# A decoder layer on 8 cores: residual copies on ScalarE, causal patterns in 32x32 tiles, another load and issue order

**Profile.** How to read it: one execution, slowest core, us unless ns; L and a number is a source line. 1 busy time by engine, 2 the same in 40 slices (tenths; PEclk the granted TensorE clock), 3 DMA queues, 4 the chain that set the end, 5 groups by cost and what they waited for, 6 DMA issues and landing times.

```text
span 69.9 us, 1612 instructions; the slowest of 8 cores (68.2 to 69.9 us)
## 1 busy us (share of the span) xinstructions
PE 56.6 (81%) x646; PEld 42.2 (60%) x646; DVE 43.0 (61%) x110; ACT 21.8 (31%) x46; POOL 14.8 (21%) x38
## 2 busy tenths in 40 slices
PE   3996999999279998696985994963999999999600
PEld 1342989786058756574853764642798779988300
DVE  4635449706609985379968499955488773534530
ACT  2802242357310223800037400059703620190000
POOL 5932000000794007600034000034000060003030
PEclk9999999999999999999999999999999999999996
DMA  0958950049994000000000000000000000000102
GB/s 0 244 85 214 328 186 14 1 158 407 410 395 167 23 0 5 0 0 0 0 0 9 0 0 0 0 9 0 0 0 0 0 0 0 0 9 0 68 7 75
DMA packets 2822, 4.92 MB, mean 70 GB/s; under 512 B 768, under 2 KB 1408, under 8 KB 2816
## 3 DMA queue, kind: packets, MB, share of 16 engines
q1 hardware_dynamic: 2672, 4.83, 21.7%
q10 hardware_dynamic: 144, 0.01, 0.2%
HBM read 4.57 MB, written 0.26 MB: 69 GB/s over the span
## 4 chain that ended last, share of the span: by engine, by line
PE 37%; DVE 19%; DMA 17%; SPq 7%; POOL 6%; issue 5%; ACT 4%; POOLq 1%; DVEq 1%
DMA row_bc<-in_rows 17%; SPq L190 7%; DVE nm L476 6%; PE GA L782 6%; PE GA L895 5%; DVE rec L482 5%; PE GB L663 3%; ACT e L344 3%; PE GA L950 3%; PE GB L788 2%; PE GA L669 2%; POOL rs_r L221 2%; PE GA L663 2%; PE S L764 2%; DVE x L434 2%
## 5 line engine op out<-in xcount | busy, mean ns | idle before, releaser
L476 DVE TENSOR_REDUCE nm<-S 128x16 bf16<-128x2048 f32 x4 | 9.1, 2286 | 1.0 <-PE S L723 0.9
L482 DVE RECIPROCAL rec<-GA 128x256 f32<-128x256 f32 x4 | 7.0, 1757 | 3.8 <-PE GA L782 3.8
L339 ACT ACTIVATE nmt<-GB 128x128 bf16<-128x128 bf16 x4 | 1.1, 280 | 15.0 <-PE GB L751 15.0
L686 PE MATMUL S<-warm_bf 128*128 128x512 bf16 x12 | 4.1, 516 | 1.1 <-DVE warm_bf L593 1.1
L344 ACT ACTIVATE e<-S,key_bias 128x1024 f32<-128x1024 f32 x4 | 4.2, 1111 | 1.5 <-PE S L773 1.5
L221 POOL TENSOR_TENSOR rs_b<-mv_b,neg_half 128x1 f32<-128x1 f32 x2 | 1.1, 548 | 16.6 <-DVE mv_b L431 16.6
L344 ACT ACTIVATE e<-S 128x1024 f32<-128x1024 f32 x4 | 3.9, 1022 | 1.8 <-PE S L773 1.8
L895 PE MATMUL GA<-t,wdn 128*128 128x128 f32 x32 | 4.1, 277 | 0.0
L895 PEld LDWEIGHTS GA<-t,wdn 128*128 128x128 f32 x32 | 4.0, 192 | 0.1
L247 POOL TENSOR_TENSOR v_a<-v_a,row_bc 128x256 f32<-128x256 f32 x2 | 1.4, 724 | 10.7 <-DMA row_bc<-in_rows 10.7
L782 PE MATMUL GA<-e,den_a 128*32 128x256 f32 x32 | 2.1, 385 | 1.8 <-POOL e L253 1.8
(11 more groups left out here) (164 smaller groups left out, 131.0 us busy)
## 6 DMA issues: line engine op xcount, KB each, us to landing
wb<-in_wb SPq DMA_DIRECT2D x2, 512.0 KB, 10.7
wa<-in_wa SPq DMA_DIRECT2D x3, 256.0 KB, 5.5
wdn<-in_wdn SPq DMA_DIRECT2D x1, 584.0 KB, 10.1
wup<-in_wup SPq DMA_DIRECT2D x1, 512.0 KB, 9.1
row_bc<-in_rows SPq DMA_DIRECT2D x1, 384.0 KB, 11.8
x_in<-in_x SPq DMA_DIRECT2D x2, 128.0 KB, 3.1
c_t<-in_ctx SPq DMA_DIRECT2D x1, 256.0 KB, 5.9
wo_a<-in_wo_a SPq DMA_DIRECT2D x1, 256.0 KB, 11.5
```

The costliest lines, as they stand in the source:

```text
L476: v.tensor_reduce(nm[b][:, :, 0:HP], S[:, :, :, :, :].rearrange("p r c a k -> p r (c a) k"), op=ALU.max, axis=AX.X, negate=True).then_inc( ...
L482: v.reciprocal(rec[b][:, :], GA[b][:, 0:HALF]).then_inc(rec_ok[b], 1)
L686: mm(bank(r).rearrange("p (n k) -> p n k", k=P), warm_bf[:, :], warm_bf[:, :].unsqueeze(1).to_broadcast([P, 4, P]), start=True, stop=True)
```

**Timings so far.**

| | us |
|---|---|
| median of 3 runs (lowest, highest) | 72.64 (71.41, 74.38) |
| the profiled execution's own time | 72.19 |
| its span, slowest core | 69.9 |
| spans of the eight cores | 68.2 to 69.9 |
| TensorE busy | 56.6 (81%) |
| VectorE busy | 43.0 (61%) |
| ScalarE busy | 21.8 (31%) |
| GpSimd busy | 14.8 (21%) |
| granted TensorE clock, over the cores | 0.986 to 1.000 |

**Reference program.**

```python
x = _layernorm(x + self_attention(x))       # ln, q, k, v with biases, 16 heads of 16, causal, softmax, Wo, bo
x = _layernorm(x + cross_attention(x, ctx)) # rmsnorm, memory mask, softmax, nan -> 0, wo; times sigmoid(x @ wg.T)
x = _layernorm(x + ffn(x))                  # 8 experts, top 2, gelu, biases bd and bu; shared expert, bs_d, bs_u
# x, ctx: (16, 128, 256) float32; mask: (16, 128) bool
#   scores = where(causal, q k / 4, -inf);  attn = where(mask, q k / 4, -inf)
#   out = sum over experts(gelu(x wd + bd) * combine) wu + combine @ bu + gelu(x ws_d + bs_d) ws_u + bs_u
```

**Modification.**

- The residuals of the first attention and of the expert layer are copied into the PSUM bank by ScalarE, and the matmuls accumulate on them. The bias row `bs_u` is now a row of `wsu`, met by a row of ones in `hs`.
- The patterns for the first layer's scores, in all four banks, and for batch 1's rough products are laid by sixteen 32x32 matmuls. Their operands are regrouped by matmuls at the start and copied out by ScalarE. The zeroing on GpSimd is gone.
- The residual of the second sum, `x1`, is made by GpSimd from `xr` and two numbers for each row, instead of by VectorE from PSUM.
- The masks are loaded as rows, by four small loads that ScalarE issues, and turned to columns by TensorE. The bias rows are loaded ahead of the context.
- `queries_b` moves from VectorE to ScalarE, and the order of the work changes on all engines.

```diff
-            load(mask_u8[:, :, :].rearrange("p b k -> p (b k)"), mask_rows_in.to_broadcast([P, NB * P]), mask_ld)
-            load(maskc_u8[:, :], mask_cols_in, mask_ld)
             load(wa[:, 2], wa_in[:, 2], wv_ld)
+            load(row_bc[:, :, :].rearrange("p a n -> p (a n)"), rows_in.to_broadcast([P, 2 * D]), rows_ld)
             load(c_t[:, :, :, :], ctx_in, c_ld)
             load(wb[:, 2:4], wb_in[:, 2:4], wkv_ld)
             load(wo_a[:, :, :], wo_a_in, woa_ld)
-            load(row_bc[:, :, :].rearrange("p a n -> p (a n)"), rows_in.to_broadcast([P, 3 * D]), rows_ld)
...
@@ gpsimd
+            def rstd_a(b):
+                pool.wait_ge(ver_ok[b], 1)
+                gp.tensor_tensor(rs_r[b][:, :], mv_r[b][:, 1:2], neg_half[:, 0:1], ALU.pow).then_inc(rsr_ok[b], 1)
+                gp.tensor_scalar(var_a[b][:, :], mv_r[b][:, 1:2], EPS_LN - EPS_R, None, ALU.add).then_inc(rsa_ok[b], 1)
+                pool.wait_ge(rsr_ok[b], 1)
+                gp.tensor_tensor(sd_r[b][:, :], mv_r[b][:, 1:2], rs_r[b][:, :], ALU.mult)
+                pool.wait_ge(rsa_ok[b], 1)
+                gp.tensor_tensor(rs_a[b][:, :], var_a[b][:, :], neg_half[:, 0:1], ALU.pow).then_inc(rsa_ok[b], 1)
+            def norm_a(b):
+                gp.tensor_scalar(x1[b][:, :], xr[b][:, :], sd_r[b][:, 0:1], rs_a[b][:, 0:1], ALU.mult, ALU.mult).then_inc(x1_ok[b], 1)
-            def residual_c(b):
-                gp.tensor_tensor(x2_b[b][:, :], x2[b][:, :], row_bc[:, 1, :], ALU.add).then_inc(x2b_ok[b], 1)
-            def drop_later_keys(b):
-                gp.affine_select(out=weights, in_=weights, compare_op=ALU.is_ge, fill=0.0, base=0, pattern=[[0, HJ], [1, P]],
...
@@ scalar
+            for r in range(NR):
+                act.dma_start(mask_u8[32 * r:32 * r + NB, :], mask_in).then_inc(mask_ld, 16)
...
+            act.wait_ge(four_mm, 1)
+            ac.activation(later_4[:, :, :].rearrange("p i k -> p (i k)"), GA[1][:, :], ACT.Copy).then_inc(four_sb, 1)
+            ac.activation(causal_4[:, :, :].rearrange("p i k -> p (i k)"), GB[1][:, :], ACT.Copy).then_inc(four_sb, 1)
...
+            def residual_a(b):
+                act.wait_ge(xbo_ok[b], 1)
+                act.wait_ge(rec_ok[b], 1)
+                ac.activation(GA[b][:, 0:D], x_bo[b][:, :], ACT.Copy).then_inc(res_ok[b], 1)
+            def residual_c(b):
+                act.wait_ge(x2_ok[b], 1)
+                act.wait_ge((h_ok[0], e_ok[1])[b], (1, job(1, NJ - 1))[b])
+                ac.activation(up_bank(b), x2[b][:, :], ACT.Copy).then_inc(res_ok[b], 1)
+            def queries_b(b):
+                act.wait_ge(qb_mm[b], 1)
+                for a in range(2):
+                    last = ac.activation(q_b[b][:, :, a, :], chunks(GB[b][:, 0:HALF]), ACT.Copy, scale=parity[:, a:a + 1])
+                last.then_inc(qb_sb[b], 1)
...
@@ vector
-            attended(0, 0)
             maxima(0, 1)
+            attended(0, 0)
             statistics_a(0)
             norm_a(0)
             normed_b(0)
-            queries_b(0)
             attended(0, 1)
             maxima(1, 0)
...
             add_b(1)
+            weighted(0)
             norm_b(1)
-            weighted(0)
@@ tensor
+            def in_tiles(pattern):
+                for i in range(NR):
+                    for r in range(NR):
+                        g = slice(32 * r, 32 * r + 32)
+                        mm(S[32 * i:32 * i + 32, r, :, :, :].rearrange("p c a k -> p (c a) k"), identb[g, g],
+                           pattern[g, i, :].unsqueeze(1).to_broadcast([32, 4, P]), start=True, stop=False,
+                           skip_group_check=True)
...
             def scores(n, b):
-                masked = (2, 3) if n == 0 else ()
-                for r in masked:
-                    mm(every_head(r), identb[:, :], later[:, :].unsqueeze(1).to_broadcast([P, 4, P]), start=True,
-                       stop=False, skip_group_check=True)
+                if n == 0:
+                    if b == 0:
+                        pe.wait_ge(four_sb, 1)
+                    in_tiles(later_4)
...
+            pe.wait_ge(ident_ok, 2)
+            patterns()
+            turn_x(0)
             causal_a(0)
-            pe.wait_ge(ident_ok, 2)
-            turn_x(0)
...
             causal_a(1)
+            maxima_a(1)
             attend_a(0)
             key_b(1)
-            maxima_a(1)
-            value_b(1)
-            residual_a(0)
-            out_a(0)
             turn_maxima(0, 1)
             scores(0, 1)
+            value_b(1)
+            out_a(0)
+            attend_a(1)
             turn_xr(0)
+            masked_b(0)
             query_b(0)
-            attend_a(1)
-            masked_b(0)
+            gate_b(0)
             maxima_b(0)
-            residual_a(1)
-            gate_b(0)
             out_a(1)
...
             down(0, (0, 1))
+            down(0, (2, 3))
+            out_b(1)
             shared_down(0)
-            out_b(1)
-            down(0, (2, 3))
+            turn_comb(0)
             spread(0)
-            turn_comb(0)
-            residual_c(0)
             up_shared(0)
...
-            residual_c(1)
             up_shared(1)
```

More of the change, by code:

```diff
@@ L69, in decoder_layer @@
         later = sb("later", [P, P], BF16)
-        drop = sb("drop", [P, P], BF16)
+        causal_4, later_4 = (sb(n, [P, NR, P], BF16) for n in ("causal_4", "later_4"))
         head_of = sb("head_of", [P, HP])
@@ L86, in decoder_layer @@
         bsd_col = sb("bsd_col", [BD, 1])
[L87 to L93, removed]
+        row_bc = sb("row_bc", [P, 2, D])
+        mask_u8 = sb("mask_u8", [P, P], U8)
+        mask_f = sb("mask_f", [P, P])
+        mask_any = sb("mask_any", [P, 1])
+        none_valid = sb("none_valid", [P, 1])
+        mask_rows = sb("mask_rows", [P, 2, P], BF16)
         valid = sb("valid", [P, NB])
@@ L96, in decoder_layer @@
         key_bias = sb("key_bias", [P, NB])
-        mask_bf = sb("mask_bf", [P, NB, P], BF16)
+        mask_bf = sb("mask_bf", [P, P], BF16)
         x_in, xn, x_bo = (each(n, [P, D]) for n in ("x_in", "xn", "x_bo"))
@@ L115, in decoder_layer @@
         o_t = each("o_t", [P, KC, P])
[L116 to L120, removed]
+        y_b, z_b, gate, x1, xr, x2, o_out = (each(n, [P, D]) for n in (
+            "y_b", "z_b", "gate", "x1_", "xr", "x2_", "o_out"))
+        parts = sb("parts", [P, 4, NB, 9])
+        mv_x, mv_r, mv_b, mv_c = (each(n, [P, 2]) for n in ("mv_x", "mv_r", "mv_b", "mv_c"))
+        rs_x, rs_a, rs_r, sd_r, var_a, rs_b, rs_c = (each(n, [P, 1]) for n in "rs_x rs_a rs_r sd_r var_a rs_b rs_c".split())
         warm = sb("warm", [P, 1])
@@ L137, in decoder_layer @@
         out_st = sem("out_st")
-        (warm_ok, fill_ok, ident_ok, pattern_ok, head_ok, rows_ok, keys_ok) = (
-            sem(n) for n in "warm_ok fill_ok ident_ok pattern_ok head_ok rows_ok keys_ok".split())
+        (fill_ok, four_mm, four_sb, ident_ok, pattern_ok, head_ok, rows_ok, mask_ok, cols_mm, keys_ok) = (
+            sem(n) for n in "fill_ok four_mm four_sb ident_ok pattern_ok head_ok rows_ok mask_ok cols_mm keys_ok".split())
         (max_mm, nm_ok, mt_mm, mt_sb, s_mm, e_ok, sum_mm, att_mm, o_ok, wo_mm) = sems(
             "max_mm nm_ok mt_mm mt_sb s_mm e_ok sum_mm att_mm o_ok wo_mm")
[L145 to L150, removed]
+        (vex_ok, rsx_ok, xn_ok, xbo_ok, t1_mm, t1_sb, qa_mm, qa_sb, ka_mm, ka_sb, va_mm, vr_sb, va_sb, ver_ok,
+         rsr_ok, rsa_ok, rec_ok, res_ok, xr_ok, x1_ok) = sems(
+             "vex_ok rsx_ok xn_ok xbo_ok t1_mm t1_sb qa_mm qa_sb ka_mm ka_sb va_mm vr_sb va_sb ver_ok "
+             "rsr_ok rsa_ok rec_ok res_ok xr_ok x1_ok")
+        (kb_mm, kb_sb, vb_mm, vb_sb, den_ok, t2_mm, t2_sb, qb_mm, qb_sb, gate_mm, gate_ok, veb_ok, rsb_ok, x2_ok) = sems(
+            "kb_mm kb_sb vb_mm vb_sb den_ok t2_mm t2_sb qb_mm qb_sb gate_mm gate_ok veb_ok rsb_ok x2_ok")
         (t3_mm, t3_sb, lg_mm, lg_sb, mid_ok, share_ok, h_mm, h_ok, hs_mm, hs_ok, comb_ok, ct_mm, ct_sb, ce_mm, hc_ok,
@@ L221, in rstd @@
                 gp.tensor_tensor(rs[b][:, :], mv[b][:, 1:2], neg_half[:, 0:1], ALU.pow).then_inc(rs_ok[b], 1)
+            def rstd_a(b):
[7 more added lines that the diff above has]
+            def norm_a(b):
+                pool.wait_ge(rsa_ok[b], 2)
+                pool.wait_ge(xr_ok[b], 1)
+                gp.tensor_scalar(x1[b][:, :], xr[b][:, :], sd_r[b][:, 0:1], rs_a[b][:, 0:1], ALU.mult, ALU.mult).then_inc(x1_ok[b], 1)
             def residual_a(b):
@@ L273, in _ @@
                              base=0, pattern=[[1, P]], channel_multiplier=-1).then_inc(pattern_ok, 1)
-            pool.wait_ge(fill_ok, 1)
+            pool.wait_ge(fill_ok, 3)
             rstd(0, mv_x, rs_x, vex_ok, rsx_ok)
             rstd(1, mv_x, rs_x, vex_ok, rsx_ok)
+            residual_a(0)
+            residual_a(1)
             value_bias(0)
-            drop_later_keys(0)
+            counted_keys(0)
+            counted_keys(1)
             value_bias(1)
-            residual_a(1)
```

(158 more changed lines are left out.)

33 lines of the change are left out of this document (12 added, 21 removed).

**Outcome.** Run time went up by 4.3%.

The changed kernel took 75.11 us, the median of 4 runs (74.83 to 75.68), against 72.17 us for the kernel before in the same comparison. The ratio is 1.043, with a 95% interval from 1.029 to 1.057: slower by about 4%. The profiled execution took 74.83 us, with a span of 72.9 us on its slowest core.

What follows compares the result with a forecast made beforehand. The prediction took the bias-row load and GpSimd's zeroing to hold the first sums, and batch 1's reciprocal the second layer's maxima. 72.64 - 4.0 - 0.4 - 0.4 = 67.8, taken as 68.0 us, between 66.3 and 70.2.

Steps and rivals of the forecast that it cites:

- 4.8 us of gains: Whole kernel: 4.0 us up to layer two's maxima, 0.4 from the second normalized copy and 0.4 in the tail.
- The load and the zeroing hold the first sums: First-layer attention: bias-row load and GpSimd zeroing delay TensorE's sums; removing both starts them near 18.1, gaining about 1.6 us.
- The front 0.5 to 0.8 us later: Kernel start: two pattern copies and four mask loads on ScalarE before the first normalized copy cost 0.5 to 0.8 us.
- The new order brings the maxima of layer two forward by 4.0 us: Up to layer two's maxima: from 33.16 to about 29.1, 4.0 us in all, including 1.6 from earlier first sums.
- batch 1's reciprocal: Before layer two's maxima: it waited for its sums behind batch 0's query, at 30.97, and the maxima followed at 33.16.
- 0.4 us from the second normalized copy: Normalized copies: moving VectorE's second one (0.54 us) to GpSimd gains some 0.4 us.
- 0.4 us in the tail: Tail: dropping two residual matmuls (0.67 and 0.59 us), partly offset by a ScalarE copy and batch 1's later x2, gains 0.4.
- The way named to the other side: Pattern sets: sixteen 32x32 tiles run serially, several us per set, about 75 us; chance 0.04 for slower by over 2%.

**Why the prediction was wrong.**

The prediction was 68.0 us with 66.3 to 70.2, and the kernel took 75.11. The side was wrong, and so was the size of the largest gains. Two steps failed. TensorE's clock was taken as unchanged, without a word on it, and it fell. And of the 4.8 us of gains that it added up, little came even where the clock held: with the clock held by added matmuls the changed kernel took 71.38 us, and the kernel before beside it 71.49 us in its one execution without a fall. In the traces the cores at full clock took 67.5 and 67.9 us, against 68.2 to 68.6 before.

**What made the kernel slower: TensorE's clock.** The prediction added durations and never asked where the new order leaves TensorE idle. The new order gathers its spare work ahead of two waits for maxima. From 33 to 36 us TensorE is busy for 1.55 to 1.97 us over the eight cores, against 2.48 to 2.77 in the kernel before. In the changed kernel 22 of 40 cores then had a mean granted clock below 0.98; in the trace five of eight fell to half clock for some us in the middle or the tail. On its slowest core the way from the last sums of layer two to the last output took 21.46 us (48.80 to 70.26); on core 4, at full clock, it took 18.21 (46.64 to 64.85). That is 3.25 us, more than the 2.9 by which the kernel got slower.

Three runs show it both ways. With nothing changed in the kernel before but the gate projections moved ahead of the mask matmuls, 30 of 40 cores fell (a mean clock below 0.98), and the time was 76.11 us, a ratio of 1.062; in the kernel before beside it 3 of 56 had. With matmuls on constants in four waits of the changed kernel no core of 32 fell, and the time was 71.38 us. With the gate projections alone put back in the changed kernel 4 of 32 cores fell, though TensorE did the same work, and the time was 71.70 to 74.12 us. As the time is that of the slowest of eight cores, one fallen core is enough.

The Trainium skill describes this for another kernel in "TensorE: Matmul & The Clock Gate", section "A second HAM failure mode: psum-queue depth-cycling": short idles between groups of matmuls came often enough there to make the clock swing between its two levels. The trace agrees in this: the longest idle of TensorE between 30 and 48 us on the slowest core was 1.34 us, and its clock fell.

**"The load and the zeroing hold the first sums": 1.6 us, measured none.** The chain of the slowest core did run through that load, for 11.82 us. But the traces of all cores of the kernel before show the sums 2.67 us after the exponentials' start on six of eight cores. Core 1:

```profile
15.32 1.94 ACT L344 ACTIVATE e<-S 128x1024 f32<-128x1024 f32 x2 [0.72 <-PE S L773]
...
16.42 1.10 POOL L253 TENSOR_SCALAR_AFFINE_SELECT e<-e 128x1024 f32<-128x1024 f32 x1 [1.25 <-ACT e L344]
...
18.00 1.07 PE L782 MATMUL GA<-e,den_a 128*32 128x256 f32 x16
```

The zeroing ends at 17.52 there, and TensorE comes to the sums at 18.00 without an idle, from the next pattern. Only on cores 3 and 4 did the sums come later, after 4.57 and 3.10 us. In the changed kernel the distance is 2.85 us on the slowest core (17.60 and 20.45): the second pattern and rough products now come first. With the bias rows alone loaded early in the kernel before, it took 71.92 us where no core fell, no less than without (71.49). The step that failed is reading the slowest core's chain as that of every core; the other spans were shorter by up to 1.7 us.

**"The front 0.5 to 0.8 us later": right at its start, with a wait left out.** The first normalized copy moved from 6.44 to 7.56 on the slowest core, but over the eight cores its median moved from 7.00 to 7.51, as forecast. Then TensorE waited on three of the eight cores for the key and value weights of layer two, on the slowest until 14.68, against 12.25 before, and the exponentials began at 17.60 instead of 15.13. On a core with no such wait they began at 15.44 (core 4) against 15.36. This made the slowest core later by more than 1 us, but it is not the loss: with the bias rows loaded behind these weights only one of eight cores was still late for them, by 0.8 us, and the kernel took 74.85 us.

**"The new order brings the maxima of layer two forward by 4.0 us": measured 0 on the slowest core.** They were at 33.16 and are at 33.18; on the two cores at full clock they were at 31.0 and 31.4, where the kernel before had 31.5 to 31.9 on its three. From the first sums to these maxima the prediction allowed 11.0 us, and it took 12.7 (20.45 to 33.18), against 13.5 before. The reordering itself worked for batch 1: its maxima of layer one came at 20.57 instead of 23.13, and its sums at 27.74 instead of 29.83. But the prediction took batch 1's reciprocal for what holds the maxima of layer two, and these are batch 0's: that step failed. In the kernel before, batch 0 went as follows:

```profile
20.84 1.76 DVE L482 RECIPROCAL rec<-GA 128x256 f32<-128x256 f32 x1 [2.22 <-PE GA L782]
...
28.77 1.13 PE L663 MATMUL GB<-t,wb 128*128 128x128 f32 x8 [0.70 <-DVE t L464]
```

In the changed kernel VectorE takes batch 1's maxima first, so batch 0's reciprocal starts 2.33 us after its sums (20.45 and 22.78) instead of 1.14 (19.70 and 20.84). The turn of batch 0's `xr` then stands behind batch 1's sums, and batch 0's query projection comes at 30.66 instead of 28.77. The maxima now wait 0.48 us for its rough products, where VectorE came to them without an idle before.

**"0.4 us from the second normalized copy": measured 0.** From one maxima to the next it took 9.53 us before and 9.54 after. The copy ran while TensorE turned `xr`; it was off the path.

**"0.4 us in the tail": measured 0.24.** At full clock the tail took 18.21 us, and 18.45 before. The side was right, the size somewhat small.

**The way named to the other side did not come.** The prediction's rival was that the small pattern matmuls run one after another, which gave about 75 us. The time is near that by luck: the sixteen 32x32 matmuls of 512 columns took 0.43 us together (15.83), side by side. The Trainium skill says in "TensorE: Matmul & The Clock Gate", section "The mechanism", that 32x32 tiles of the array at different positions overlap. The trace agrees: in the kernel before, two matmuls of the full array with as many columns took 0.59 us. The loss came from a cause that the prediction did not list.

What stays open: why one core falls and its neighbour with nearly the same timeline doesn't. The late weights may have a part in it. In the five traces of the changed kernel and of its four variants (two waits filled, four filled, gate projections put back, bias rows later) these weights came late on six cores, so that the first projection began 0.8 to 1.6 us later than on the others, and all six fell; of the 34 others 7 did. No run tries this alone, and such a wait isn't needed: with the gate projections moved in the kernel before no core waited, and three of the eight traced fell. The share of the two dropped residual matmuls in the bunching was not tried on its own either.

**What to carry to other kernels.**

Before moving matmuls out of a wait, look at where TensorE's idle time will then stand, stretch by stretch: the total mattered less here than its bunching. A move of two projections cost 4.3 us (76.11 against 71.85), and only about 0.6 of it on a core whose clock held. With several cores, read the chain of a typical core beside that of the slowest; what is removed on the slowest alone is worth only its distance to the next. And follow each batch's own chain when another's work is put ahead of it on an engine. Matmuls on constants in the waits are a cheap test of whether a loss is the clock.

**What was not expected of the hardware.**

- TensorE's clock fell to half although no idle of it between 20 and 48 us was longer than 1.34 us on any core of the changed kernel. On the slowest core it stayed there for about four slices of 1.8 us.
- Whether a core falls (a mean clock below 0.98) differs between cores and executions of one program: 2 to 6 of 8 in the changed kernel, 3 to 7 with the gate projections moved ahead. The kernel before had 3 of 56 cores fallen on one chip and 10 of 56 on another.
- With the gate projections moved ahead a fallen core cost 2.8 to 4.4 us: spans were 69.1 to 69.3 us at 1.000, 72.0 at 0.953 and 73.6 at 0.930. In the changed kernel the tail took 18.21 us at full clock, 19.44 on a core at 0.976 and 21.46 on one at 0.953.
